# Key-value products of a four-block transformer step: two batches before the first queries, none in the first feed-forward layer

**Trace summary.** One profiled execution on the slowest core, in us unless ns is written; L12 is line 12 of the kernel. 1 busy time (PEld: TensorE's weight loads), 2 busy tenths in 40 slices (PEclk: granted clock), 3 DMA queues, 4 the chain that ended last, 5 costly groups with the idle time before them and its releaser, 6 DMA issues.

```text
span 158.6 us, 2899 instructions; the slowest of 8 cores (157.1 to 158.6 us)
## 1 busy us (share of the span) xinstructions
PE 149.1 (94%) x1049; PEld 119.2 (75%) x1049; DVE 106.8 (67%) x286; ACT 87.4 (55%) x158; POOL 32.5 (20%) x34
## 2 busy tenths in 40 slices
PE   7649999999999989999999999999999999899993
PEld 6524457678887878889866887888889977578992
DVE  0539756874779768738978699998338946755641
ACT  3006344469988866289693294944566522262630
POOL 2601304220149971000010100000000001115910
PEclk9996999999999999999999999999999999999999
DMA  5799999999996400059992069999999563000000
GB/s 100 204 315 322 286 338 280 303 376 306 325 335 209 159 0 0 4 124 296 273 320 85 0 153 298 291 306 329 331 340 337 174 189 106 6 0 0 0 0 33
DMA packets 9715, 31.13 MB, mean 196 GB/s; under 512 B 1499, under 2 KB 3558, under 8 KB 8166
## 3 DMA queue, kind: packets, MB, share of 16 engines
q1 hardware_dynamic: 9558, 30.96, 63.1%
q10 hardware_dynamic: 144, 0.00, 0.0%
HBM read 30.82 MB, written 0.13 MB: 195 GB/s over the span
## 4 chain that ended last, share of the span: by engine, by line
PE 80%; DVE 7%; DMA 5%; issue 2%; ACT 2%; SPq 1%; POOL 0%; DVEq 0%; ACTq 0%
PE ps L697 19%; PE ps L728 16%; PE ps L617 8%; PE ps L568 6%; DMA ct<-ctx_t 5%; PE ps L707 5%; PE ps L817 3%; PE ps L834 3%; PE ps L580 3%; PE ps L722 2%; PE ps L790 2%; PE ps L552 2%; PE ps L844 1%; PE ps L545 1%; PE ps L631 1%
## 5 line engine op out<-in xcount | busy, mean ns | idle before, releaser
L940 ACT ACTIVATE high_ring<-up_ring 128x1024 fp32r<-128x1024 f32 (+3 forms) x30 | 27.7, 975 | 4.7 <-DMA up_ring<-w_in 4.7
L728 PE MATMUL ps<-down_ring,ht 128*128 128x256 f32 (+2 forms) x116 | 27.8, 380 | 0.0
L1339 DVE TENSOR_TENSOR low_ring<-up_ring,high_ring 128x1024 fp32r<-128x1024 f32 (+2 forms) x24 | 26.1, 1127 | 0.0
L697 PE MATMUL ps<-high_ring,xt_h 128*128 128x512 f32 (+3 forms) x60 | 23.9, 400 | 0.0
L501 POOL TENSOR_TENSOR rstd<-var_eps,mhalf 128x1 f32<-128x1 f32 x8 | 4.7, 591 | 91.6 <-DVE var_eps L1192 81.4
L728 PEld LDWEIGHTS ps<-down_ring,ht 128*128 128x128 f32 (+2 forms) x116 | 20.7, 190 | 2.4 <-issue 0.3
L697 PE MATMUL ps<-low_ring,xt_h 128*128 128x512 f32 (+3 forms) x60 | 22.3, 373 | 0.0
L1037 ACT ACTIVATE s_act<-ps,rstd 128x512 f32<-128x512 f32 (+5 forms) x18 | 10.8, 602 | 15.7 <-PE ps L697 12.8
L697 PE MATMUL ps<-high_ring,xt_l 128*128 128x512 f32 (+3 forms) x60 | 17.4, 372 | 0.0
L519 POOL TENSOR_TENSOR low_ring<-up_ring,high_ring 128x1024 fp32r<-128x1024 f32 (+1 forms) x6 | 12.6, 2135 | 3.7 <-issue 3.7
L617 PE MATMUL ps<-kv_w,ct 128*128 128x512 f32 (+1 forms) x32 | 13.1, 548 | 0.0
(11 more groups left out here) (224 smaller groups left out, 249.1 us busy)
## 6 DMA issues: line engine op xcount, KB each, us to landing
up_ring<-w_in SPq DMA_DIRECT2D x11, 1024.0 KB, 9.3
down_ring<-w_in SPq DMA_DIRECT2D x12, 512.0 KB, 9.4
down_ring<-w_in SPq DMA_DIRECT2D x4, 384.0 KB, 9.2
up_ring<-w_in SPq DMA_DIRECT2D x2, 768.0 KB, 12.9
ct<-ctx_t SPq DMA_DIRECT2D x2, 512.0 KB, 7.6
cn<-ctx_n SPq DMA_DIRECT2D x1, 1024.0 KB, 11.7
up_ring<-w_in SPq DMA_DIRECT2D x2, 512.0 KB, 15.2
rest_w<-rest_in SPq DMA_DIRECT2D x1, 1024.0 KB, 18.6
```

Of the source, the lines that this page charges most:

```text
L697: last = pe.matmul(dst, src[:, k, :], half(g, a, a + group.width), start=p == 0, stop=p == len(parts) - 1)
L728: last = pe.matmul(ps[:, Y_BANK, 0:D], ht[0:size, g % 2, a:a + P], down_ring[0:size, slot, c * D:(c + 1) * D], start=first and c == 0, sto ...
L940: return act.activation(dst, src, ACT.Copy)
L1339: last = dve.tensor_tensor(low_halves(g, a, b), weights(g, a, b), highs(g, a, b).bitcast(F32), ALU.subtract)
```

**Starting point.**

| what | value |
|---|---|
| device time, median of 3 executions | 161.08 us (160.81 to 161.38) |
| the profiled execution: span of its slowest core (core 4) | 158.6 us |
| spans of the 8 cores | 157.1 to 158.6 us |
| granted TensorE clock, mean of a core | 1.000 on six cores, 0.988 on cores 3 and 4 |
| TensorE busy | 149.1 us, 94% |
| VectorE, ScalarE, GpSimd busy | 67%, 55%, 20% |
| TensorE busy and DMA share, 0 to 8 us | 5.38 us, 0.65 at 156 GB/s |
| the same, 8 to 11.3 us | 1.31 us, 0.96 at 318 GB/s |
| TensorE busy and granted clock, 11.3 to 18.3 us | 7.00 us at 0.76 |
| TensorE busy, 22.4 to 41 us | 18.56 of 18.60 us |
| the same, 41 to 60 us and 60 to 80 us | 18.41 of 19.00 us, 19.81 of 20.00 us |
| first loads, in order of issue | x 128 KB, ident 64 KB, attn0_w 256 KB, ct 2 x 512 KB, kv_w 2 x 256 KB, cn 1024 KB |

**Reference program.**

```python
# block 0: attention straight on the context, the 54 largest scores of each row kept
scores = coef * jnp.einsum('bsd,bnd->bsn', Q, K_mem)          # K_mem = V_mem = context
thr = jax.lax.top_k(scores, clip_k)[0][..., -1:]
scores = jnp.where(scores < thr, -jnp.inf, scores)
x = x + softmax(scores) @ V_mem @ W_o.T
x = x + moe0(layernorm(x))                                    # 8 experts, top 2, gelu
# block 1: its keys and values depend on the context alone
k_raw = context @ Wk.T
v_raw = context @ Wv.T
k = _rmsnorm(k)                                               # per head of 8 columns
```

**Change tried.** The key-value weights are loaded as one transfer, right behind the identity, and the turned context in two halves of four batches each instead of two halves of 128 rows; the query weights stand between the halves. The list of tasks is new: tasks 0 and 1 (batches 0 and 1, with values) stand in front of the first queries, tasks 2 to 4 (batches 2 and 3 with values, 4 and 5 keys alone) in the sort, batch 6's keys in the gap and batch 7's keys at the end of `attend0`. No task is left in the first feed-forward layer. Two more spare matmuls follow the first turn of the tokens. ScalarE copies tasks 0 and 1 out ahead of the softmax, and GpSimd squares all keys but the last task's before it takes the second root.

```diff
@@ -39,10 +39,9 @@
-TASKS = [(0, 1, True), (1, 1, True), (2, 1, True), (4, 1, False), (3, 1, True), (5, 1, False), (6, 2, False)]
+TASKS = [(0, 1, True), (1, 1, True), (2, 1, True), (3, 1, True), (4, 2, False), (6, 1, False), (7, 1, False)]
 TASK_BANKS = [0, 1, 0, 4, 1, 0, 1]
-SORT_TASKS, GAP_TASK, END_TASK = [0, 1, 2], 3, 4
-TASKS_AFTER = [[5], [6]]
+FIRST_TASKS, SORT_TASKS, GAP_TASK, END_TASK = [0, 1], [2, 3, 4], 5, 6
 TURNS_AFTER = [[], [0], [1]]
@@ -100,7 +99,7 @@
 WARM_START = 6
 WARM_TURN = [0, 0, 2, 0, 1, 1, 0, 1]
-WARM_TURNED = [5, 0, 1, 0, 1, 0, 0, 1]
+WARM_TURNED = [7, 0, 1, 0, 1, 0, 0, 1]
 WARM_QUERIES, WARM_WEIGHTS = 1, 2
@@ -250,7 +249,7 @@
         ld_wo = sem("ld_wo")
-        ld_ct, ld_kv = [sem(f"ld_ct{k}") for k in range(K)], [sem(f"ld_kv{k}") for k in range(K)]
+        ld_ct, ld_kv = [sem("ld_ct_first"), sem("ld_ct_second")], sem("ld_kv")
         ld_x, ld_ident, ld_a0, ld_cn, ld_rest, ld_gates, ld_b1, ld_b2, ld_coef, ld_gb = (sem(n) for n in (
             "ld_x", "ld_ident", "ld_a0", "ld_cn", "ld_rest", "ld_gates", "ld_b1", "ld_b2", "ld_coef", "ld_gb"))
         ld_dec, ld_mask, ld_headmask = sem("ld_dec"), sem("ld_mask"), sem("ld_headmask")
@@ -421,11 +420,15 @@
         def _(sp):
             sp.dma_start(x[:, :], x_in).then_inc(ld_x, 16)
             sp.dma_start(ident[:, :], ident_in).then_inc(ld_ident, 16)
+            sp.dma_start(kv_w[:, :, :].rearrange("p k d -> p (k d)"), kv_in).then_inc(ld_kv, 16)
+
+            def load_context(half):
+                t = slice(half * T // 2, (half + 1) * T // 2)
+                sp.dma_start(ct[:, :, t], ctx_t.rearrange("(k p) t -> p k t", p=P)[:, :, t]).then_inc(ld_ct[half], 16)
+
+            load_context(0)
             sp.dma_start(attn0_w[:, 0, :, :].rearrange("p k d -> p (k d)"), attn0_in[:, 0:K * D]).then_inc(ld_a0, 16)
-            for k in range(K):
-                sp.dma_start(ct[:, k, :], ctx_t[k * P:(k + 1) * P, :]).then_inc(ld_ct[k], 16)
-            for k in range(K):
-                sp.dma_start(kv_w[:, k, :], kv_in[:, k * 2 * D:(k + 1) * 2 * D]).then_inc(ld_kv[k], 16)
+            load_context(1)
             sp.dma_start(cn[:, :, 0:D], ctx_n.rearrange("b p d -> p b d")).then_inc(ld_cn, 16)
             sp.dma_start(attn0_w[:, 1, :, :].rearrange("p k d -> p (k d)"), attn0_in[:, K * D:2 * K * D]).then_inc(ld_wo, 16)
             sp.dma_start(rest_w[:, GATE_AT[0]:], rest_in[:, GATE_AT[0]:]).then_inc(ld_gates, 16)
@@ -507,11 +510,10 @@
             power(0)
             pool.memset(ed[:, :], 0.0).then_inc(diag_zero, 1)
             pool.memset(vo[:, :, :, G4:2 * G4], 1.0).then_inc(const_ready, 1)
-            for j in SORT_TASKS:
+            for j in range(END_TASK):
                 key_squares(j)
             power(1)
-            for j in range(len(SORT_TASKS), len(TASKS)):
-                key_squares(j)
+            key_squares(END_TASK)
             def low_up(g):
                 for p, (a, b) in enumerate(halves_of(g)):
@@ -608,12 +610,16 @@
                 b, n, values = TASKS[j]
                 if TASK_BANKS[j] in TASK_BANKS[:j]:
                     before = max(i for i in range(j) if TASK_BANKS[i] == TASK_BANKS[j])
-                    pe.wait_ge(vo_ready, with_values(before))
+                    if TASKS[before][2]:
+                        pe.wait_ge(vo_ready, with_values(before))
+                    else:
+                        pe.wait_ge(kf_ready, before + 1)
+                if j == 0:
+                    pe.wait_ge(ld_kv, 16)
+                pe.wait_ge(ld_ct[b // (B // 2)], 16)
                 width = 2 * D if values else D
                 for i in range(n):
                     for k in steps:
-                        if j == 0:
-                            pe.wait_ge(ld_kv[k], 16)
                         last = pe.matmul(ps[:, TASK_BANKS[j], i * D:i * D + width], ct[:, k, keys(b + i)], kv_w[:, k, 0:width],
                                          start=k == 0, stop=k == K - 1)
                 if K - 1 in steps:
@@ -637,15 +643,17 @@
                 stay_busy(WARM_START)
                 pe.wait_ge(ld_ident, 16)
                 turn(0)
+                for j in FIRST_TASKS:
+                    keys_values(j)
                 pe.wait_ge(ld_a0, 16)
                 for e in range(K):
                     for k in range(K):
                         last = pe.matmul(ps[:, Q_BANKS[e], 0:P], attn0_w[:, 0, k, e * P:(e + 1) * P], tokens(0, k),
                                          start=k == 0, stop=k == K - 1)
                     last.then_inc(q_ps[e], 1)
-                pe.wait_ge(ld_ct[0], 16)
+                pe.wait_ge(ld_ct[1], 16)
                 pe.wait_ge(qd_ready[0], 1)
-                own_keys(3, ready=[(ld_ct[1], 16), (qd_ready[1], 1)]).then_inc(sc_ps, 1)
+                own_keys(3, ready=[(qd_ready[1], 1)]).then_inc(sc_ps, 1)
                 for j in SORT_TASKS:
                     keys_values(j)
                 pe.wait_ge(ep_ready, 1)
@@ -751,9 +759,6 @@
                         up(g0 + i)
                     if 1 <= i <= count:
                         hidden_turn(g0 + i - 1)
-                    if n == 0 and i < len(TASKS_AFTER):
-                        for j in TASKS_AFTER[i]:
-                            keys_values(j)
                     if n == 0 and i == 0:
                         pe.wait_ge(gate_ready, 1)
                         pe.transpose(ps[0:f.experts + 1, X_BANK, 0:P], gates[:, 0:f.experts + 1], ident[:, :]).then_inc(gt_ps, 1)
```

**Effect.** Change in run time: +3.6%.

| | before | after |
|---|---|---|
| device time, median | 161.47 us (160.81 to 162.59, 8 executions) | 167.5 us (166.65 to 183.72, 8 executions) |
| ratio | | 1.0363, 95% interval 1.0324 to 1.0403 |
| the profiled execution: device time, span of the slowest core | span 158.6 us | 167.76 us, span 165.8 us (core 3) |
| spans of the 8 cores | 157.1 to 158.6 us | 159.5 to 165.8 us |

What follows compares the result with a forecast made beforehand. TensorE was taken to bound the kernel, through useful work's start and gaps left by moved products. 5.2 less 1.0 for returned products less about 0.9 for the clock gave 3.3 us slower: 164.2 us, 162.2 to 166.0 in 8 of 10 cases.

Steps and rivals of the forecast that it cites:

- 5.2 us at the start: Start of the kernel: scores would end at about 16.5 us instead of 11.25 us, 5.2 us later.
- TensorE sets the end, and nothing later gives anything back: From 22.4 to 80 us TensorE is idle under a microsecond, so useful work's start and gaps left set the time.
- The eight first products take 3.8 us: Ahead of the queries: eight wide matmuls take 3.8 us, by the 1.88 us for four.
- its way to 166 us: Start: longer idle time ahead of 9.9 us brings the lower clock to more cores or the first products; 166 us.
- The products start at 9.9 us: Start: kv_w and the first context half, 1216 KB, land at about 9.9 us; nothing useful starts earlier.
- Queries, the copy and the scores take 2.9 us: Behind the first products: queries 0.9 us, their copy, no longer hidden behind the load, 0.7, scores 1.3.
- Core 4's slow fill of the sort comes back, 0.9 us in the mean: Sort: core 4's fill took 7.1 instead of 5.6 us at clock 0.76; about 0.9 us mean gain expected.
- 1.0 us comes back of the 3.5 us of products that were taken out: Attention's end (0.9), gates' gap (0.9), first layer's second gap (1.7): most covered latency, so 1.0 us counted.
- the gates and the root: First layer: gates also wait for GpSimd's root, now behind batch 6's squares; a reason little returns, no separate size.
- The wait for the gated hidden values of group 1 (hid): First layer: hid of group 1 ends at 32.7 us behind VectorE's own queue; removed products covered this latency.
- The products in the sort are worth the same 5.6 us as before: Sort: the products that fill it are worth 5.6 us at full clock, the same as before.

**Why the prediction missed the size.**

The main cause of the slowdown is that useful work on TensorE starts too late and too slowly. The new start puts 1216 KB of loads, and the key-value products that need them, in front of the first queries. On four cores these products start behind 10.8 us, on a TensorE that has been idle for 2.1 to 2.4 us, and run for the most part at the lower of its two clock levels; the first scores end 6.5 us later than before in the mean of the cores. With the start alone put back (loads, products and spare matmuls) the kernel was 1.8% slower than before instead of 3.6%, and its spans were 3.5 us shorter in the mean of the profiled executions, 2.7 us in the mean of all those that the ratios count. The new order of the loads alone, with every product in its old place, made the kernel before 1.9% slower, so the order may be all of this half; the products in front without the new order were not measured.

The other half, 2.0 us of span in the profiled execution, is that 3.4 us of products were moved ahead, 2.9 us of which showed at the end of the sort, and only 0.9 us came back behind it. A part of what did not come back is the root of the norm's variance, which GpSimd now makes behind a square: with the root put back in front of the square TensorE waited 0.63 instead of 1.48 us for the gates, and 0.84 us came back.

The forecast was 164.2 us, slower by 3.1 us; measured was 1.0363 times before, 5.9 us more. In the mean of the cores the forecast added 5.2 us at the start and took off 0.9 for the clock and 1.0 for products moved away, in all 3.3 us. The profiles have 6.5 us at the start, 0.5 back from there to the end of the sort and 0.5 back from there to block 1, in all 5.5 us. Point by point:

- **TensorE sets the end, and nothing later gives anything back.** Right: TensorE is busy 93% of the span, and from block 1 on both kernels take 117.5 us.
- **The eight first products take 3.8 us.** This is the step that failed. They took 5.22 us in the mean, 1.4 us more than the term of the sum, and 6.68 us on the core that ended last. The 1.88 us for four wide products came from a stretch in which TensorE had long been busy. Here it was idle just before, and on most cores the level had not yet risen. On core 3 the fourteen spare rows took 3.19 us, 0.23 us each, against 1.73 us on core 7, and behind 2.39 us of idle time the products began 0.85 us apart. That is the 1.2 GHz level: where a granted clock of 0.50 is on record (core 0 of the kernel with the root put back, 11.5 to 14 us) the same products are 0.85 us apart too, and 0.43 us at 1.00. One core, with as slow spares and 2.18 us idle, ran them at the high level all the same, so the level is by core and by execution. With 32 instead of 14 spare rows, up to the landing or past it, the products took 3.60 to 3.67 us on seven cores. The prediction had this as its way to 166 us and not as the likeliest case, and its rows are all of core 4. Core 4's ten spare rows had taken 1.28 us, but on cores 0, 1, 2, 5, 6 and 7 of the kernel before they took 2.34 us, at the low level. Core 4 and core 0 of the kernel before:

```profile
5.51 1.28 PE L545 MATMUL ps<-spare 128*128 128x128 f32 x10
```

```profile
5.10 2.34 PE L545 MATMUL ps<-spare 128*128 128x128 f32 x10
```

- **The products start at 9.9 us, by interpolation between landings of before.** Too early for the cores that count: 10.2 us in the mean, but 8.1 to 11.25 us by core, and above 10.8 us on four. The interpolation held the rate of before. The new start moved 1.49 MB in the first 10 us instead of 1.87 MB. Context pieces of 2 KB instead of 4 KB are a part of that: in the same order of loads, whole rows moved 1.79 MB and column halves 1.55 MB.
- **Queries, the copy and the scores take 2.9 us.** 0.8 us too long: from the end of the products to the end of the scores it was 2.1 us. Most of the copy ran beside the queries (0.1 us of it stood between them and the scores on core 3), and the scores took 1.08 us in one piece.
- **Core 4's slow fill of the sort comes back, 0.9 us in the mean.** Half of it. In the profiled execution the products behind the scores run at the full level on all cores (5.43 us for 16), but from the end of the scores to the end of the sort only 0.5 us came back in the mean (6.2 to 5.7 us), and the low level has moved into the first products.
- **1.0 us comes back of the 3.5 us of products that were taken out.** Too much by half: it was 0.5 us. 0.7 us came back behind the attention's end, and 0.2 us in the mean (0.4 on core 3 against core 4 of before) was lost again ahead of it. VectorE's column means, whose first part ran beside the last products of the sort before, now start behind TensorE's turn of the softmax weights and end at 28.07 us on core 3, 0.5 us behind the attention's product, and hold up the scaling of its output (avn). Of the reasons given, the gates and the root were right: the wait for the gates is 1.48 us, and with the root put back it is 0.63 us. The wait for the gated hidden values of group 1 (hid) was right in kind: on core 3 they were ready at 40.5 us, 10.3 us behind the end of the attention, as they were before (32.7 less 22.4).
- **The products in the sort are worth the same 5.6 us as before.** Right: they took 5.43 us, and TensorE waited 0.35 us for the end of the sort.

The low level in the first products fits a rule of the Trainium skill, page "TensorE: Matmul & The Clock Gate", section "Part 1: The HAM clock gate", which puts it as "the default state is throttled, and activity releases the throttle". The rows agree: on all eight cores the first twelve spare rows take 2.93 us, 0.24 us each, the low level; the same eight products take 6.68 us where the spares before them were still slow, and 3.67 us on a core whose spares were fast and that idled 0.95 us. The core that ran them at the high level behind slow spares shows that the moment of the release isn't read from the idle time alone.

**What to carry to other kernels.**

Work that is pulled to the front of a kernel is priced at the clock level that TensorE has there, and by when its operands land on the slowest core; read the first microseconds on every core, not on the one that ended last. Taking a product out of a gap gives back its duration only if something else is ready to run there; where it covered a wait for a norm or gates, little comes back, here 0.9 of 3.4 us with the start put back. A new order of loads is a change of its own: here it alone cost half of the loss, so it is worth a run of its own. An operation that one engine does on the side (here a square of 0.6 us) must not be put ahead of a small one that the critical chain waits for.

**What the runs showed of the hardware.**

- A granted clock of 1.00 in the profile doesn't say that TensorE runs at 2.4 GHz from the start. On core 3 of the changed kernel the spare rows took 0.23 us each, at the 1.2 GHz level, in a stretch where the row reads 1.00:

```profile
5.00:9.00 4.00, 3.65 (x16) 1.00 0.83 182
11.00:15.00 4.00, 3.75 (x5) 1.00 1.07 331
```

  The weight loads of its first products are 0.85 us apart in the second stretch:

```profile
12.24 0.34 PEld L623 LDWEIGHTS ps<-kv_w,ct 128*128 128x128 f32 x1 [0.52 <-issue]
13.09 0.34 PEld L623 LDWEIGHTS ps<-kv_w,ct 128*128 128x128 f32 x1 [0.52 <-issue]
```

  On core 0 of the kernel with the root put back ahead of the square they are as far apart, with the clock on record as 0.50:

```profile
11.56 0.34 PEld L624 LDWEIGHTS ps<-kv_w,ct 128*128 128x128 f32 x1 [0.47 <-issue]
12.41 0.34 PEld L624 LDWEIGHTS ps<-kv_w,ct 128*128 128x128 f32 x1 [0.52 <-issue]
```

  The packed trace of core 3 of the changed kernel has no record of the clock ahead of 17.31 us, and the view reads 1.00 where there is none. The first record agrees with the durations: 16.24 us on core 0, whose products took 6.28 us, 8.73 us on core 4 and 4.29 us on core 7, whose products took 3.67 us. Until the first record the durations have to be read.
- A fall comes late behind the idle time that precedes it. On core 0 of the kernel with the root put back TensorE was idle from 7.0 to 10.0 us, the products began at 9.97 us 0.5 and 0.43 us apart, and the clock fell only between 11.0 and 11.5 us (0.59 in that window), with TensorE busy again for a microsecond.
- Cutting a [256 x 1024] load into column halves instead of row halves, with the same bytes and order, took the DMA's rate between 6 and 10 us from 276 to 199 GB/s in the mean of the cores (from 223 and 393 to 145 and 170 on core 0), and the bytes moved by 10 us from 1.79 to 1.55 MB. These two ran on different chips; over all seven profiled kernels it was 1.79 to 1.87 MB with whole rows and 1.49 to 1.63 MB with column halves.
